# First stage of an eight-core transformer layer: V in half units, a fixed order of units, later mask cast and later w1 sums

## The edit

V half units, their order, and what moves in the queues.

The weights of V are cut into two halves of 512 columns, each loaded whole before the other (`wv0`, then `wv1`, then `wk`). V becomes 32 units of 16 matmuls (tile i, half k), computed in the order of a table, from tile 2 on: first the left halves, the right ones from tile 5. K starts at step 6 and is laid out by the same table. V has four staging buffers of 512 columns for two of 1024, and two PSUM banks used in turn. VectorE's rotary step of K moves ahead of the next tile's statistics, and the cast of the causal mask (with its wait for the load of the mask) from before tile 0 to tile 4. In SyncE's queue the x load goes first, w1 loads start at step 6, three per tile, and ScalarE's sums at step 7, three per tile; the tables of cosine and sine go from step 1 to step 3.

```diff
-    wv_h = inp("wv", [128, ND * 1024])
+    wv_h = inp("wv", [2, 128, ND * 512])
-        (0, "wv_sb", ND * 1024, BF16), (32, "wk_sb", ND * 1024, BF16),
+        (0, "wv_sb0", ND * 512, BF16), (16, "wv_sb1", ND * 512, BF16),
-        (192, "vst0", 1024, BF16), (194, "vst1", 1024, BF16),
+        (192, "vst0", 512, BF16), (193, "vst1", 512, BF16),
+        (194, "vst2", 512, BF16), (195, "vst3", 512, BF16),
...
+    v_at = {2: [(0, 0)], 3: [(1, 0), (2, 0)], 4: [(3, 0)],
+            5: [(4, 0), (0, 1)], 6: [(5, 0), (1, 1)], 7: [(6, 0), (2, 1)],
+            8: [(7, 0), (3, 1), (4, 1), (5, 1)], 9: [(6, 1), (7, 1)],
+            10: [(8, 0), (9, 0)], 11: [(10, 0), (8, 1)],
+            12: [(11, 0), (9, 1)], 13: [(12, 0), (10, 1)],
+            14: [(13, 0), (11, 1)], 15: [(14, 0), (12, 1)],
+            16: [(15, 0), (13, 1), (14, 1), (15, 1)]}
+    v_out_at = {i + 1: [v_place[x] for x in xs] for i, xs in v_at.items()
+                if i < 7}
+    v_out_at[8] = [v_place[x] for x in v_at[7] + v_at[8][0:2]]
+    v_out_at[9] = [v_place[x] for x in v_at[8][2:4]]
+    k_rope_at = {7: [0], 8: [1, 2]}
+    for i in range(9, NT):
+        k_rope_at[i] = [i - 6]
...
@@ A_sync
-            for _ in range(2):
-                if i >= 1:
+            if i + 3 < NT:
+                xload(i + 3)
+            for _ in range(3):
+                if i >= 6:
                     w1_load(s, n)
                     n += 1
-            if i + 3 < NT:
-                xload(i + 3)
-            if i == 1:
+            if i == 3:
                 s.dma_start(out=cosk[:], in_=cos_h[:, :]
...
@@ A_vec
-        v.wait_ge(S("tri_ld"), 16)
-        v.tensor_copy(trib[:], trif[:])
...
+            for u in k_rope_at.get(i, []):
+                rope_k(u)
             if i + 1 < NT:
                 stats(i + 1)
             if i >= 1:
                 turned_q(i - 1)
-            if i >= 5:
-                rope_k(i - 5)
+            if i == 4:
+                v.wait_ge(S("tri_ld"), 16)
+                v.tensor_copy(trib[:], trif[:])
...
@@ A_act
-        def v_out(i):
...
+        def v_out(m):
+            if m >= 4:
+                s.wait_ge(S(f"a_vs{m % 4}"), 16 * (m // 4))
+            s.wait_ge(S("a_vmm"), m + 1)
+            s.copy(vst[m % 4][:], pV[m % 2][:]).then_inc(S("a_vev"), 1)
...
-            for _ in range(2):
-                if i >= 2:
+            for _ in range(3):
+                if i >= 7:
                     w1sum(n)
                     n += 1
-            if i >= 4:
-                v_out(i - 4)
+            for m in v_out_at.get(i, []):
+                v_out(m)
...
@@ A_pe
-        def proj_v(i):
+        def proj_v(i, k):
+            m = v_place[(i, k)]
             xg = xng[(i // 4) % 2]
             t.wait_ge(S("a_en"), 2 * (i + 1))
-            for k in range(2):
-                if i >= 1:
-                    t.wait_ge(S("a_vev"), 2 * i + k - 1)
+            if m >= 2:
+                t.wait_ge(S("a_vev"), m - 1)
...
-            if i >= 3:
-                proj_v(i - 3)
-            if i >= 4:
-                proj_k(i - 4)
+            for k, x in enumerate(v_at.get(i, [])):
+                proj_v(*x)
+                if i == 8 and k == 1:
+                    proj_k(2)
+                    proj_k(3)
+                if i >= 10 and k == 0:
+                    proj_k(i - 5)
+            if i in (6, 7):
+                proj_k(i - 6)
+            if i == 9:
+                proj_k(4)
         turn_q(NT - 1)
...
+        proj_k(11)
+        for k, x in enumerate(v_at[NT]):
+            proj_v(*x)
+            if k == 1:
+                proj_k(12)
+        for u in range(13, 16):
+            proj_k(u)
...
@@ A_pool
+        for k in range(2):
+            for j in range(4):
+                g.dma_start(out=wv[k][:, j * 2048:(j + 1) * 2048],
+                            in_=wv_h[k, :, j * 2048:(j + 1) * 2048]
+                            ).then_inc(S(f"a_wv{k}"), 16)
...
         for i in range(NT):
+            for u in k_rope_at.get(i, []):
+                k_add(u)
             if i >= 1:
                 xq_store(i - 1)
             if i % 4 == 1 and i >= 4:
                 xn_store(i // 4 - 1)
-            if i >= 5:
-                v_store(i - 5)
-            if i >= 5:
-                k_add(i - 5)
+            for m in v_out_at.get(i, []):
+                v_store(m)
```

More of the change, by code:

```diff
@@ L140, in build_nc @@
     m_ = lay("pa", [
-        (0, "wv_sb", ND * 1024, BF16), (32, "wk_sb", ND * 1024, BF16),
+        (0, "wv_sb0", ND * 512, BF16), (16, "wv_sb1", ND * 512, BF16),
+        (32, "wk_sb", ND * 1024, BF16),
         (64, "xng0", ND * 512, BF16), (80, "xng1", ND * 512, BF16),
@@ L158, in build_nc @@
         (202.25, "identf", 128, F32), (202.75, "trif", 128, F32)])
-    wv, wk = m_["wv_sb"], m_["wk_sb"]
+    wv, wk = row_of(m_, "wv_sb", 2), m_["wk_sb"]
     xld, xng, xnbf = row_of(m_, "xld", 3), row_of(m_, "xng", 2), \
@@ L164, in build_nc @@
     rka, rkb = m_["rka"], m_["rkb"]
-    kst, vst = row_of(m_, "kst", 2), row_of(m_, "vst", 2)
+    kst, vst = row_of(m_, "kst", 2), row_of(m_, "vst", 4)
     w1junk, w1part, bnst, stc = m_["w1junk"], m_["w1part"], m_["bnst"], \
@@ L318, in build_nc, with v_last @@
     W1U = 27
+    v_at = {2: [(0, 0)], 3: [(1, 0), (2, 0)], 4: [(3, 0)],
[6 rows of a table added]
+    v_seq = [x for i in range(NT + 1) for x in v_at.get(i, [])]
+    v_place = {x: n for n, x in enumerate(v_seq)}
+    v_out_at = {i + 1: [v_place[x] for x in xs] for i, xs in v_at.items()
[3 more added lines that the diff above has]
+    for i in range(9, NT):
+        v_out_at[i + 1] = [v_place[x] for x in v_at[i]]
+    k_rope_at = {7: [0], 8: [1, 2]}
+    for i in range(9, NT):
+        k_rope_at[i] = [i - 6]
+    def v_last(tb):
+        return 1 + max(n for n, (i, k) in enumerate(v_seq) if i // 4 == tb)
     def w1_load(s, n):
@@ L369, in A_sync @@
                             ).then_inc(S("a_cs"), 16)
-            if i == 3:
+            if i == 6:
                 for j, row in enumerate((g2_h, bb2_h)):
@@ L374, in A_sync @@
                                 ).then_inc(S("a_gb"), 16)
-            if i == 9:
+            if i == 12:
                 s.wait_ge(S("a_gt"), 1)
@@ L507, in A_vec @@
                 turned_q(i - 1)
-            if i >= 5:
-                rope_k(i - 5)
-            if i == 6:
+            if i == 4:
+                v.wait_ge(S("tri_ld"), 16)
+                v.tensor_copy(trib[:], trif[:])
+            if i == 9:
                 split_gb()
         turned_q(NT - 1)
-        for u in range(11, 16):
+        for u in range(10, 16):
             rope_k(u)
@@ L545, in turned_x @@
                 s.wait_ge(S("a_kmm"), 4 * (tb - 1))
-                s.wait_ge(S("a_vmm"), 2 * 4 * (tb - 1))
+                s.wait_ge(S("a_vmm"), v_last(tb - 2))
                 s.wait_ge(S(f"a_xs{tb % 2}"), 16 * (tb // 2))
@@ L553, in turned_x @@
                        ).then_inc(S("a_en"), 1)
-        def v_out(i):
-            if i >= 2:
-                s.wait_ge(S(f"a_vs{i % 2}"), 16 * (i // 2))
-            for k in range(2):
-                s.wait_ge(S("a_vmm"), 2 * i + k + 1)
-                s.copy(vst[i % 2][:, k * 512:(k + 1) * 512], pV[k][:]
-                       ).then_inc(S("a_vev"), 1)
+        def v_out(m):
[3 more added lines that the diff above has]
+            s.copy(vst[m % 4][:], pV[m % 2][:]).then_inc(S("a_vev"), 1)
         def w1sum(n):
@@ L591, in A_act @@
             s.mul(xq8[i % 2][:], bu[:], c(QS)).then_inc(S("a_q"), 1)
-            for _ in range(2):
-                if i >= 2:
+            for _ in range(3):
+                if i >= 7:
                     w1sum(n)
                     n += 1
-            if i >= 4:
-                v_out(i - 4)
+            for m in v_out_at.get(i, []):
+                v_out(m)
         turned_x(NT - 1)
-        for i in range(NT - 4, NT):
-            v_out(i)
+        for m in v_out_at[NT]:
+            v_out(m)
+        for m in range(2 * NT - 4, 2 * NT):
             w1sum(n)
             n += 1
+            v_out(m)
         while n < NW1:
@@ L617, in turn_q @@
             ins.then_inc(S("a_tq"), 1)
-        def proj_v(i):
-            if i == 0:
-                t.wait_ge(S("a_wv"), 64)
+        def proj_v(i, k):
+            m = v_place[(i, k)]
             xg = xng[(i // 4) % 2]
             t.wait_ge(S("a_en"), 2 * (i + 1))
-            for k in range(2):
-                if i >= 1:
-                    t.wait_ge(S("a_vev"), 2 * i + k - 1)
[L627 to L634, removed]
+            if m >= 2:
+                t.wait_ge(S("a_vev"), m - 1)
+            for dc in range(ND):
+                if i == 0 and dc == 0:
+                    t.wait_ge(S(f"a_wv{k}"), 64)
+                ins = t.matmul(pV[m % 2][:],
+                               xg[:, dc * 512 + (i % 4) * 128:
+                                  dc * 512 + (i % 4 + 1) * 128],
+                               wv[k][:, dc * 512:(dc + 1) * 512],
```

(34 more changed lines are left out.)

## What the kernel has to compute

```python
x  = L0_attn_u                               # [8, 2048, 2048], one [2048, 2048] to a core
xn = layernorm(x)
# attention: W_in gives v (1024 columns), k (1024), q (4096)
v, k, q = xn @ Wv.T, xn @ Wk.T, xn @ Wq.T    # 8 kv heads, 32 q heads of 128
q, k    = rope(q), rope(k)
s = causal_softmax(q @ k.T / sqrt(128)) @ v @ W_out.T
# feed-forward, both matmuls with quantised activations and ternary weights
wq(w)   = clip(round(w / mean(|w|)), -1, 1) * mean(|w|)
h = gelu(silu(act_quant(rms_norm(xn)) @ wq(w1).T + b1))
g = silu(act_quant(rms_norm(layer_norm(h))) @ wq(w2).T + b2)
out = x + s * g
```

## Baseline

| | |
|---|---|
| time, median of 3 | 4182.46 us |
| the profiled execution, slowest core's span | 4170.7 us (cores 4136.0 to 4170.7 us) |
| busy share of the span | PE 92%, DVE 62%, ACT 52%, POOL 28% |
| last K matmuls of the first stage end | about 370 us |
| `xld<-x` x16, 1024 KB, issue to landing | 12.4 us (median) |
| `w1c<-w` x128, 1024 KB, issue to landing | 8.8 us (median) |
| first `bn_stats` on x tile 0 | 8.16 us |
| PE busy, in 25 us stretches from 0 to 150 us | 0.00, 4.54, 2.77, 10.49, 16.60, 21.45 us |
| granted clock in the same stretches | 1.00, 1.00, 1.00, 0.95, 0.70, 0.91 |
| DMA in the same stretches | 198, 187, 224, 326, 313, 270 GB/s |
| PE idle before `pV` and `pK`, 0 to 370 us | 22.2 us on ScalarE's V evictions, 2.8 us on VectorE's rotary step |

### One profiled run, no edit

How to read it: one execution, slowest core, us unless ns; L and a number is a source line. 1 busy time by engine, 2 the same in 40 slices (tenths; PEclk the granted TensorE clock), 3 DMA queues, 4 the chain that set the end, 5 groups by cost and what they waited for, 6 DMA issues and landing times.

```text
span 4170.7 us, 69292 instructions; the slowest of 8 cores (4136.0 to 4170.7 us)
## 1 busy us (share of the span) xinstructions
PE 3817.6 (92%) x22496; PEld 1981.1 (47%) x22804; DVE 2602.3 (62%) x3652; ACT 2176.0 (52%) x3050; POOL 1176.4 (28%) x1200
## 2 busy tenths in 40 slices
PE   1889999999999959987899999999999989998998
PEld 1444444444444423333356555555565656654444
DVE  4772356666667558877647787778777767732211
ACT  3662306566645544777846566666666656631010
POOL 0334443444444442220002232222232222221100
PEclk9999999999999979999999999999999999999999
DMA  9879968888858985988754666565665754567643
GB/s 238 267 262 254 290 213 295 284 286 291 280 204 279 288 306 160 250 273 257 223 192 140 196 181 202 170 185 178 198 192 162 179 154 152 168 161 234 171 139 96
DMA packets 219030, 902.06 MB, mean 216 GB/s; under 512 B 50324, under 2 KB 66964, under 8 KB 158648
## 3 DMA queue, kind: packets, MB, share of 16 engines
q1 hardware_dynamic: 171896, 713.03, 55.1%
q0 software_dynamic: 46784, 184.58, 14.7%
HBM read 737.49 MB, written 201.95 MB: 225 GB/s over the span
## 4 chain that ended last, share of the span: by engine, by line
PE 67%; DMA 13%; DVE 6%; issue 5%; DVEq 3%; ACT 2%; SPq 2%; POOL 1%; ACTq 1%; POOLq 0%
PE pF L881 16%; PE pM L1830 14%; PE pO L2122 9%; PE pQa L693 5%; PE pAV L1808 4%; PE pTp L1789 4%; PE pS L1771 4%; DMA wch<-w 3%; DMA ga<-h_sc 2%; PE pQ L1465 2%; PE pV L628 2%; PE pK L647 2%; PE pL L1487 2%; DMA w1c<-w 2%; DMA rbc<-r_sc 2%
## 5 line engine op out<-in xcount | busy, mean ns | idle before, releaser
L1830 PE MATMUL pM<-w2b,x2q 128*128 128x512 fp8e4 x3520 | 925.9, 381 | 18.0 <-DVE mz L1275 12.1
L881 PE MATMUL pF<-w1b,xq1q 128*128 128x512 fp8e4 x4096 | 887.7, 380 | 8.6 <-DVE abuf L993 6.8
L1993 ACT ACTIVATE Pp<-pS,nmx 128x1024 bf16<-128x1024 f32 (+7 forms) x768 | 662.2, 865 | 443.4 <-DVE nmx L1869 373.9
L1869 DVE TENSOR_REDUCE nmx<-pS 128x1 f32<-128x1024 f32 (+3 forms) x512 | 571.5, 1120 | 228.1 <-PE pS L1771 126.6
L881 PEld LDWEIGHTS pF<-w1b,xq1q 128*128 128x128 bf16 x4096 | 401.1, 98 | 494.7 <-issue 13.9
L2047 POOL TENSOR_TENSOR otm<-oev,rbc 128x512 f32<-128x512 f32 x128 | 164.2, 1283 | 1147.6 <-DMA rbc<-r_sc 1129.6
L2122 PE MATMUL pO<-wob,at 128*128 128x512 bf16 x2007 | 441.7, 380 | 12.3 <-DMA at<-at_sc 10.1
L1830 PEld LDWEIGHTS pM<-w2b,x2q 128*128 128x128 bf16 x3520 | 320.6, 98 | 227.3 <-issue 30.2
L1085 POOL TENSOR_TENSOR abuf<-abuf,gbc 128x1024 f32<-128x1024 f32 x128 | 301.8, 2358 | 372.5 <-DVE hst L945 370.5
L1808 PE MATMUL pAV<-PT,vb 128*128 128x256 bf16 x2176 | 302.2, 274 | 53.4 <-DVE oev L1936 37.9
L1789 PE MATMUL pTp<-identb,Pp 128*128 128x128 bf16 x4352 | 348.3, 219 | 0.0
(11 more groups left out here) (167 smaller groups left out, 5238.3 us busy)
## 6 DMA issues: line engine op xcount, KB each, us to landing
w1c<-w SPq DMA_DIRECT2D x128, 1024.0 KB, 8.8
wch<-w SPq DMA_DIRECT2D x128, 1024.0 KB, 10.2
x2q<-xq_sc SPq DMA_DIRECT2D x55, 2048.0 KB, 11.2
h_sc<-abuf POOLq DMA_DIRECT2D x128, 512.0 KB, 6.4
ga<-h_sc SPq DMA_DIRECT2D x64, 1024.0 KB, 8.9
rbc<-r_sc SPq DMA_DIRECT2D x128, 512.0 KB, 4.7
xq_sc<-x2p SPq DMA_DIRECT2D x64, 512.0 KB, 8.9
xld<-x SPq DMA_DIRECT2D x16, 1024.0 KB, 12.4
```

The costliest lines, as they stand in the source:

```text
L881: ins = t.matmul(pF[u % 4][:, nb * 512:(nb + 1) * 512], xq1q[qt // 4][:, qt % 4 * D + dc * 128: qt % 4 * D + (dc + 1) * 128], w1b[bp % 2][ ...
L1830: ins = t.matmul(pM[:], x2q[r % 2][:, oc * 128:(oc + 1) * 128], w2b[db % 2][:, oc * 512:(oc + 1) * 512], start=(oc == 0), stop=(oc == NOC ...
L1869: v.tensor_reduce(nmx[w % 4][:, o:o + 1], pS[n % 2][:, 0:cols], AX.X, ALU.max, negate=True).then_inc(S("f_mx"), 1)
L1993: ins = s.activation(Pp[n % 3][:, i * 512:i * 512 + cols], pS[n % 2][:, i * 512:i * 512 + cols], AF.Exp, bias=nmx[w % 4][:, o:o + 1], accu ...
```

## On the chip

The kernel now needs 0.56% more time.

The changed kernel takes 4207.48 us (median of 8 runs). Against the kernel before, run beside it on the same chips, the ratio is 1.0056 with a 95% interval of 1.0040 to 1.0072: slower by about 0.6%, some 23 us, where a gain of 50 us was forecast.

What follows compares the result with a forecast made beforehand. It took x transport and the chain to bound the first tiles, then TensorE: tile 7 58 us earlier, 7 us owed, other effects zero, so the last K unit near 320 instead of 370 us; 4132 us, range 4108 to 4160.

Steps and rivals of the forecast that it cites:

- Three waits come off the chain of waits: First tiles: VectorE's mask wait of 22.8 us and two w1 load waits, 24.0 and 28.3 us, all go.
- Tile 7 is turned near 105 us: First tiles: x arrives every 12.4 us, tile 7 at 95 us, plus 10 us chain; turned 58 us earlier.
- TensorE then owes one K unit more than before, 7 us: When tile 7 is turned: one K unit fewer done than before, costing TensorE 7 us.
- Plus or minus nothing for V evictions, a third w1 sum per tile and crowded queues: From tile 7 on: shrinking eviction waits against fuller ScalarE and crowded queues, counted as zero.
- TensorE bounds the Q units, so the 50 us reach the end: Behind the last K unit: TensorE bounds 32 Q units, so the 50 us gain is kept.
- The w1 sums have more than 300 us of slack: ScalarE's w1 sums: more than 300 us of slack, so they do not hold up the gain.
- what is won or lost ahead of the feed-forward stage reaches the end: After the Q units: the 50 us won earlier reach the kernel's end.
- strongest way to the other side: From tile 7 on: slow x tiles and w1 loads starving V stores lose all early gain and 10 us more, 4192 us.

Runs made afterwards that it cites:

- Three reorderings: Changed kernel with K weight loads behind first int8 stores, V evicted ahead of w1 sums, Q weight loads behind last K stores: 4154.23 us, ratio to before 0.9925.

## Review

### Why the prediction was wrong

The forecast was 50 us faster; the kernel became 0.56% slower (ratio to the kernel before 1.0056, interval 1.0040 to 1.0072). The main cause of the outcome: the reordered program put short work that others wait for behind long work that nobody needs yet, in GpSimd's queue and on ScalarE. So a head start of 31.3 us at tile 7 had become a lag of 15.4 us at the last K matmul, and another 12.9 us were lost behind it. Three reorderings that touch no arithmetic and no bytes turn the ratio from 1.0056 into 0.9925. In the K part the largest is the V eviction behind three w1 sums: moved ahead of them, the last K matmul starts 24.3 us earlier and the ratio falls to 0.9999.

Point by point, all milestones as means over the 8 cores (a tile is turned when TensorE transposes it):

- **Three waits come off the chain of waits: right.** The wait of 22.8 us for the mask and the two w1 waits of 24.0 and 28.3 us are gone; tile 2 is turned at about 36 us instead of 58, tile 3 at 46 instead of 83.
- **Tile 7 is turned near 105 us: wrong; it was 130.6 us (161.9 before).** The step took the x tiles' landing time, one per 12.4 us, as what bounds the first tiles. Behind tile 0 no tile waited for x. VectorE stood 36.2 us, from 49.4 to 85.6 us, for the store of tile 0's int8 rows, which was issued at 32.3 us behind 4 MB of V and 4 MB of K weights and landed at 85.5 us, 1.3 us after the last of them. With the mask cast alone put back ahead of tile 0 the ratio was 1.0057, unchanged: what the late cast won was spent waiting here. In the kernel before the same store was issued at 53.9 us and landed at 81.4 us, 4.7 us before its buffer was needed. The Trainium skill, "DMA: Bandwidth & Descriptors", section "Two DMAs through the same engine are not ordered", says that inside one queue of one DMA engine descriptors start in order. The trace agrees: the first two int8 stores, behind the weights, took 53.2 and 44.5 us, and the next four 3.2 to 11.4 us. The Trainium skill says in section "SWDGE vs HWDGE vs iDMA" of the same page that each DMA engine takes turns between GpSimd's queue and the others. The trace agrees here too: x tiles, in SyncE's queue, landed within 11.5 us (median) in the same 110 us.
- **A part of that was not had by reordering this queue.** With the K weights put behind the first stores alone, tile 4 was turned at 60.3 us instead of 92.5, but tile 7 only at 122.0, because a V store then took 42.5 us behind the same weights. The ratio was 1.0025.
- **TensorE then owes one K unit more than before, 7 us: mis-sized.** When tile 7 was turned, one K unit was done where before it had been three, so it owed two, 14 us.
- **Plus or minus nothing for V evictions, a third w1 sum per tile and crowded queues once TensorE is nearly full: wrong, and the largest miss.** From tile 7 to the last K matmul it took 256.5 us, 209.8 before. Two owed K units are 14 us of that; the other 33 us the forecast had at nothing. The waits for V evictions rose to 29.7 us (22.2 before) instead of shrinking, since ScalarE made three sums ahead of them and waited 26.5 us for their loads. The waits for the rotary step rose from 2.8 to 13.4 us where the new order puts K units back to back. Behind such gaps TensorE also ran slower: its mean granted clock between the first and the last K matmul was 0.925, 0.964 before. With the evictions ahead of the sums the eviction waits fell to 5.9 us and the clock rose to 0.975; the rotary waits stayed. The kernel before evicted behind two sums, so a part of these 24.3 us was probably there to be had before the change. What the back-to-back K units alone cost was not tried, so how the 33 us split between the two causes stays open.
- **TensorE bounds the Q units, so the 50 us reach the end: wrong for the Q units.** The stretch from the last K matmul to the feed-forward stage grew from 226.7 to 239.6 us. In the new order the last three K units follow one another; their stores, each behind a 1 MB load of Q weights, made GpSimd wait four times 8 to 10 us, and TensorE's waits for the rotary step of Q grew from 4.8 to 12.9 us. With these loads moved behind the stores the stretch was 222.0 us.
- **The w1 sums have more than 300 us of slack: wrong, without effect here.** In the kernel before the last sum ended at about 537 us and TensorE used the result at 565.0 us, 28 us later; in the changed kernel it was 38 us, and with all three reorderings 18 us. TensorE waited for them in none of the three, but by these numbers a kernel 50 us faster up to there would have left them little room (an estimate).
- **That what is won or lost ahead of the feed-forward stage reaches the end: right.** From there both kernels take the same, 3557.8 and 3556.6 us.

The prediction's strongest way to the other side was that V stores starve from tile 7 on. The stores that did starve were others: the K stores at the end of the stage, for which GpSimd waited 35.2 us, and the int8 store at its start, for which VectorE waited 36.2 us. That its 4192 us lies near the 4207.48 us measured is in part luck.

### What to carry to other kernels

When a change lets an engine run ahead, list every buffer that it will reuse sooner, and look in which queue the store that frees it stands and how many bytes of loads are ahead: here stores issued at 32.3 and 42.2 us behind 8 MB of weights in GpSimd's queue landed at 85.5 and 86.7 us. Put bulk loads behind the small stores that somebody waits for, in the order in which they are needed, and an eviction that TensorE waits for ahead of sums that nobody waits for. And an order that bunches units of one kind (K after K after K) must be read against the stores of that kind, not only against the engine that computes them.

### What the runs showed of the hardware

- GpSimd's queue moved its first 8 MB in 84.2 us, beside x in SyncE's queue, at a DMA busy share of 0.89 to 1.04 in stretches of 25 us up to 75 us: about 10 us per MB. Two stores behind them took 53.2 and 44.5 us, the next four 3.2 to 11.4 us.
- Gaps often cost twice in these traces: after a gap of 7.11 us 32 matmuls of 512 columns took 9.20 us, and after one of 5.00 us 9.74 us, where back-to-back groups took 7.07 us. Behind three gaps of 2.81 us it was 8.75, 8.44 and 7.07 us. The mean granted clock of the whole execution was lower by about 0.007 (0.971 and 0.972 by die, 0.979 and 0.978 before).
